# Subtractions exchanged between GpSimd and VectorE in a four-layer gated convolution with Strassen-like products

## The chip, the cores and the metric

The kernel runs on one core of one Trainium2 chip. The metric is device time in microseconds (us) of one execution. The core's engines run independently and meet only through semaphores: TensorE (matrix products), VectorE, ScalarE and GpSimd (elementwise work), and SyncE, which here issues most DMAs. In the profile they are PE, DVE, ACT, POOL and SP; PEld is TensorE's loading of weights.

## The reference

The input x has the shape (64, 16, 8, 1024), float32. Four layers follow one another, each with its own weight W (1024x1024), bias b and threshold 0.1:

```python
def layer(x, W, b, threshold):
    n = group_norm(x, groups=32)                  # over the 128 rows of a sample, 32 channels a group, eps 1e-5
    gated = n * sigmoid(n @ W.T + b)
    return x + where(abs(gated) < threshold, 0, gated)
```

So a layer is one product of 8192 rows by a 1024x1024 matrix, a normalisation before it, and a gate, a threshold and a sum behind it.

## The kernel before

**Products.** Both the normalised input and the weights are cut in 2x2 blocks, and the product of the 2x2 blocks is made with seven block products and sums of blocks in place of eight block products (the Strassen-Winograd scheme). The seven are the phases `A11_B11, A12_B21, S2_T2, S1_T1, S3_T3, S4_B22, A22_T4`. `T1` to `T4` are sums of input blocks, `S1` to `S4` sums of weight blocks. float32 is kept by splitting: each operand is a float16 high part and a float16 low part (the operand less its high part), and a product is three matmuls: high times high, low times high, high times low. ScalarE makes the high parts (line 554 for the input, 595 for the weights), and the subtractions for the low parts are the work that the change moves.

**Steps.** A layer has 8 steps, each of 1024 rows (two blocks of 512), so there are 32 steps. In a step TensorE makes 7 phases of 4 tiles of 12 matmuls, 336 in all. A step is divided in 14 slots, two to a phase; every engine has its own instruction stream, in which tables (`LOAD_SLOT`, `STAT_SLOT`, `NORM_SLOT`, `HIGH_SLOT`, `LOW_SLOT`, `T_SLOT`, ...) say in which slot a piece of work is written. Slots set the order inside an engine alone; between engines semaphores do. An engine works strictly in its order: an instruction that waits holds up all behind it.

**Around the products.** Each operand of a phase has two halves, written here as phase.0 and phase.1 (tiles of 128x1024). `n_hi` and `n_lo` have a ring of three phases. For each half of each output block VectorE adds saved products (`add_saved`, line 649), ScalarE applies the sigmoid (521), VectorE multiplies with the normalised input (688), ScalarE takes the magnitude (529), VectorE applies the threshold (695, `kept`), GpSimd issues a DMA that adds x from memory (`add`, 869), and SyncE stores the sum (373). There are eight such chains in a step; C11.0 is the first. The blocks of the next step are loaded, their statistics taken on VectorE (706 to 717), their coefficients computed on GpSimd (`coefficients`, 852 to 860), and they are normalised on ScalarE (539).

**Weights.** The weights of layer 0 are prepared ahead of step 0 and during it: `scale_piece` (912) scales them, `combine` (921 to 932, order 0 to 3) forms the sums of blocks on GpSimd in place, ScalarE makes the high part and VectorE the low part. `low_weights` works in four parts: part 0 is the two unsummed blocks, part 1 `S1` and `A22`, part 2 `S2` and `S4`, part 3 `S3`. `combine` 1 overwrites what part 0 reads and waits for it, `combine` 3 waits for part 1. The weights of layers 1 to 3 are prepared in four steps of the layer ahead, one quarter in each (the second to the fifth step of layers 0 to 2, twelve **preparation steps**); the other steps are called plain here. There the high and low parts go through one small buffer each (`split_hi`, `split_lo`), which SyncE stores to memory (385): ScalarE writes the high part of part 1 only when the two stores of the high part of part 0 have landed.

**What the change touches.** `low_part` is on VectorE (731) for four of the fourteen halves of a step and on GpSimd (875) for ten; the set `LOW_ON_POOL` says which, and there is a semaphore for each engine. `low_weights` is on VectorE (768). The eight input sums of a step, `t1` to `t4` for two halves each, are on GpSimd (886, 894, 899, 906); `t1` of the next step stands in slots 7 and 8 of a step, `t2` in slots 12 and 14, `t3` in 4 and 5, `t4` in 6 and 9. `t_a` holds T1 and then T3, `t_b` T2 and then T4, so that each sum waits until the low part that read the old contents is made.

Of the kernel before, what the change touches and what calls it, by code (L numbers as in the profile page):

```python
# [31 lines left out]
PHASES = 7  # L32
# [32 lines left out]
LOW_ON_POOL = {(A11_B11, 1), (A12_B21, 1), (S2_T2, 0), (S2_T2, 1), (S1_T1, 0), (S3_T3, 0), (S3_T3, 1), (S4_B22, 1),  # L65
               (A22_T4, 0), (A22_T4, 1)}

T1, T2, T3, T4 = range(4)
T_SLOT = {(T1, 0): -7, (T1, 1): -6, (T2, 0): -2, (T2, 1): 0, (T3, 0): 4, (T3, 1): 5, (T4, 0): 6, (T4, 1): 9}
# [7 lines left out]
def build(nc, x_dram, w_dram, b_dram, thr_dram, w_split, out_dram):  # L77
# [6 lines left out]
    with ExitStack() as ctx:  # L84
# [70 lines left out]
        lo_dve = sem("lo_dve")  # L155
        lo_pool = sem("lo_pool")
# [90 lines left out]
        def low_count(step, phase, pair):  # L247

            on_pool = (phase, pair) in LOW_ON_POOL
            order = [q for q in itertools.product(range(PHASES), range(2)) if (q in LOW_ON_POOL) == on_pool]  # L250
            return len(order) * step + order.index((phase, pair)) + 1

        def wait_low(engine, step, phase, pair):
            engine.wait_ge(lo_pool if (phase, pair) in LOW_ON_POOL else lo_dve, low_count(step, phase, pair))  # L254

# [387 lines left out]
        def _(dve):  # L643
# [84 lines left out]
            def low_part(step, phase, pair):  # L728
                dve.wait_ge(hi_ready, split_pair(step, phase, pair))
                q, rows = (PHASES * step + phase) % N_RING, slice(2 * pair, 2 * pair + 2)  # L730
                nc.vector.tensor_tensor(n_lo[:, q, rows, :], low_source(step, phase, pair), n_hi[:, q, rows, :],
                                        ALU.subtract).then_inc(lo_dve, 1)

# [23 lines left out]
            def low_weights(layer, e, part):  # L757
                n = prep_index(layer, e)
                dve.wait_ge(w_hi_ready, weights_done(layer, e, part))
                src = part_source(layer, e, part)  # L760
                if layer == 0:
                    hi, lo = w_first(e, part)(w_hi), w_first(e, part)(w_lo)
                else:
                    if part > 0:
                        dve.wait_ge(lo_stored, 16 * (7 * (n - QUARTER) + stores_until[part - 1]))
                    size = len(PART_PHASES[part])
                    hi, lo = split_hi[:, 0:size, :], split_lo[:, 0:size, :]
                nc.vector.tensor_tensor(lo, src, hi, ALU.subtract).then_inc(w_lo_ready, 1)  # L768
# [13 lines left out]
            low_part(0, A11_B11, 0)  # L782
            scale_weights(0, 2)
            scale_weights(0, 3)
            for e in range(QUARTER):
                low_weights(0, e, 0)
            spread_coef(1)
            statistics(0, 4)
            statistics(0, 5)
            aggregate(2)  # L790
            low_part(0, A12_B21, 0)
            statistics(0, 6)
            statistics(0, 7)
            aggregate(3)
            for e in range(QUARTER):
                if e % 2 == 0:
                    spread_coef(2 + e // 2)
                for part in range(1, 4):
                    low_weights(0, e, part)

            for slot in range(-SLOTS, SLOTS * steps + 2):
# [44 lines left out]
        def _(pool):  # L846
# [25 lines left out]
            def low_part(step, phase, pair):  # L872
                pool.wait_ge(hi_ready, split_pair(step, phase, pair))
                q, rows = (PHASES * step + phase) % N_RING, slice(2 * pair, 2 * pair + 2)
                nc.gpsimd.tensor_tensor(n_lo[:, q, rows, :], low_source(step, phase, pair), n_hi[:, q, rows, :],  # L875
                                        ALU.subtract).then_inc(lo_pool, 1)

            def wait_normed(step, quarter, pair):
                pool.wait_ge(normed_act, norm_count(step, quarter, pair))

            def t1(step, b):
                wait_normed(step, B11, b)
                wait_normed(step, B12, b)
                if step > 0:
                    wait_low(pool, step - 1, S3_T3, b)
                nc.gpsimd.tensor_tensor(t_a[:, 2 * b:2 * b + 2, :], normed(B12, step, b), normed(B11, step, b),  # L886
                                        ALU.subtract).then_inc(t_ready[T1], 1)

            def t2(step, b):
                wait_normed(step, B22, b)  # L890
                if step > 0:
                    wait_low(pool, step - 1, A22_T4, b)
                pool.wait_ge(t_ready[T1], t_count(step, b))
                nc.gpsimd.tensor_tensor(t_b[:, 2 * b:2 * b + 2, :], normed(B22, step, b), t_a[:, 2 * b:2 * b + 2, :],  # L894
                                        ALU.subtract).then_inc(t_ready[T2], 1)

            def t3(step, b):
                wait_low(pool, step, S1_T1, b)
                nc.gpsimd.tensor_tensor(t_a[:, 2 * b:2 * b + 2, :], normed(B22, step, b), normed(B12, step, b),
                                        ALU.subtract).then_inc(t_ready[T3], 1)  # L900

            def t4(step, b):
                wait_normed(step, B21, b)
                wait_low(pool, step, S2_T2, b)
                rows = t_b[:, 2 * b:2 * b + 2, :]
                nc.gpsimd.tensor_tensor(rows, normed(B21, step, b), rows, ALU.subtract).then_inc(t_ready[T4], 1)

            def scale_piece(layer, e, h):
# [4 lines left out]
                    .then_inc(scaled_pieces, 1)  # L913

# [30 lines left out]
            for e in range(QUARTER):  # L945
                scale_piece(0, e, 0)
                scale_piece(0, e, 1)
                if e == 1:
                    low_part(0, A11_B11, 1)
            low_part(0, A12_B21, 1)  # L950
            for e in range(QUARTER):
                if e < 2:
                    coefficients(2 + e)
                for order in range(4):
                    combine(0, e, order)
            for slot in range(-SLOTS, SLOTS * steps + 2):
                step, r = divmod(slot, SLOTS)
                prep = prep_of(step)
                for split in splits_of(slot, LOW_SLOT):
                    if split[1:] in LOW_ON_POOL:  # L960
                        low_part(*split)
                for at, (t, b) in in_slot(slot, T_SLOT, 0):
                    if t == T1:
                        t1(at, b)
                    if t == T2:
                        t2(at, b)
                    if t == T3:
                        t3(at, b)
                    if t == T4:
                        t4(at, b)  # L970
# [45 lines left out]
```

## Time and profile before

| what | value |
|---|---|
| median of 3 runs | 2568.3 us (2563.14 to 2573.93) |
| the profiled execution | 2567.93 us |
| its span, first to last instruction | 2566.4 us |
| busy: PE, DVE, ACT, POOL | 2367.4, 2045.3, 1991.7, 1937.0 us |
| mean granted clock of TensorE | 0.982 of full speed |

A row of a timeline gives the start of an instruction, its duration (which includes time that it stands at the engine's head and can't go on), engine, line and operation, and in brackets how long the engine was idle before it and who ended that. A row of windows gives the busy time of every engine in a stretch. `x1` behind a row counts merged instructions.

### The profile page before, as it was taken

Reading aid. Unit: us, or ns where it says so; the run is one execution under the profiler, and the core shown is the slowest. Engines: PE = TensorE matmul, PEld = TensorE weight load, DVE = VectorE, ACT = ScalarE, POOL = GpSimd, SP = SyncE. Lnnn points to the kernel's source line nnn. Section 1 sums busy time; section 2 is a strip of 40 time slices with the busy share of each in tenths; the row PEclk is TensorE's granted clock in tenths of the full one; section 3 lists DMA queues with packets and bytes.
Section 4 is the critical chain, followed back from the end, with each engine's and each line's share of the span. In section 5 each row is a group of like instructions: output and inputs, shape, how many; then the busy total and the mean of one; then the engine's idle time right before and its main releaser. Section 6 shows DMA issues by size and latency. Waiting matters only on the chain. (4 is left out here: it accounts for less than half of the span.)

```text
span 2566.4 us, 32764 instructions
## 1 busy us (share of the span) xinstructions
PE 2367.4 (92%) x10816; PEld 1060.5 (41%) x10816; DVE 2045.3 (80%) x2660; ACT 1991.7 (78%) x3458; POOL 1937.0 (75%) x1446
## 2 busy tenths in 40 slices
PE   4498898999999889999999998899999999999997
PEld 2143343344444334344444443344444444444443
DVE  5688898887778888887877898888787877777864
ACT  5887777788778777788888777778878887779873
POOL 4977877787777678777777877887777777777773
PEclk9699999999999999999999999999999999999998
DMA  4367577766877666877687777568778766677645
GB/s 148 97 167 183 155 211 184 180 181 154 246 221 203 187 169 165 211 171 193 170 243 193 195 194 203 156 179 206 175 196 253 184 161 158 175 195 193 163 113 131
DMA packets 244202, 465.64 MB, mean 181 GB/s; under 512 B 16448, under 2 KB 37952, under 8 KB 244032
## 3 DMA queue, kind: packets, MB, share of 16 engines
q1 hardware_dynamic: 174400, 329.32, 37.7%
q0 software_dynamic: 69632, 134.23, 31.4%
q8 instruction: 85, 1.39, 0.2%
q14 instruction: 85, 0.70, 0.1%
HBM read 307.25 MB, written 156.24 MB: 181 GB/s over the span
## 5 line engine op out<-in xcount | busy, mean ns | idle before, releaser
L450 PE MATMUL banks<-n_hi,w_hi 128*128 128x512 f16 x3584 | 1368.2, 382 | 132.5 <-POOL n_lo L875 81.4
L450 PE MATMUL banks<-n_lo,w_hi 128*128 128x512 f16 x3584 | 1366.8, 381 | 0.0
L450 PE MATMUL banks<-n_hi,w_lo 128*128 128x512 f16 x3584 | 1366.7, 381 | 0.0
L539 ACT ACTIVATE n<-xs,coef 128x128 f32<-128x128 f32 x2048 | 848.9, 497 | 12.7 <-DVE coef L724 12.7
L450 PEld LDWEIGHTS banks<-n_hi,w_hi 128*128 128x128 f16 x3584 | 352.2, 98 | 586.5 <-POOL n_lo L875 112.4
L521 ACT ACTIVATE banks<-banks,bias,z_scale 128x512 f32<-128x512 f32 x512 | 361.5, 742 | 277.7 <-DVE banks L649 273.8
L450 PEld LDWEIGHTS banks<-n_hi,w_lo 128*128 128x128 f16 x3584 | 352.6, 98 | 428.8 <-issue 10.4
L450 PEld LDWEIGHTS banks<-n_lo,w_hi 128*128 128x128 f16 x3584 | 352.5, 98 | 417.9 <-issue 9.1
L869 POOL DMA_DIRECT2D gated<-out_t x192 | 237.8, 1239 | 251.6 <-DVE gated L695 249.5
L695 DVE SCALAR_TENSOR_TENSOR gated<-banks,threshold,gated 128x1024 f32<-128x1024 f32 x256 | 328.4, 1283 | 92.2 <-ACT banks L529 88.9
L529 ACT ACTIVATE banks<-gated 128x1024 f32<-128x1024 f32 x256 | 260.9, 1019 | 152.1 <-DVE gated L688 152.1
L706 DVE BATCH_NORM_STATS2 stats<-xs 128x6 f32<-128x256 f32 x1024 | 353.9, 414 | 17.0 <-DMA xs<-x_t 12.4
L875 POOL TENSOR_TENSOR n_lo<-t_b,n_hi 128x1024 f16<-128x1024 f32 x128 | 309.6, 2419 | 55.7 <-ACT n_hi L554 55.7
L688 DVE SCALAR_TENSOR_TENSOR gated<-banks,n 128x1024 f32<-128x1024 f32 x256 | 308.1, 1203 | 27.3 <-ACT banks L521 15.9
L875 POOL TENSOR_TENSOR n_lo<-n,n_hi 128x1024 f16<-128x1024 f32 x96 | 245.7, 2559 | 17.3 <-ACT n_hi L554 17.3
L768 DVE TENSOR_TENSOR split_lo<-landed,split_hi 128x1024 f16<-128x1024 f32 (+1 forms) x48 | 191.9, 3997 | 82.0 <-ACT split_hi L595 70.7
L875 POOL TENSOR_TENSOR n_lo<-t_a,n_hi 128x1024 f16<-128x1024 f32 x96 | 232.9, 2426 | 0.0
L649 DVE TENSOR_TENSOR banks<-u_sum,banks 128x1024 f32<-128x1024 f32 x128 | 156.2, 1220 | 64.6 <-PE banks L450 64.6
L554 ACT ACTIVATE n_hi<-n 128x1024 f16<-128x1024 f32 x192 | 201.5, 1050 | 2.8 <-PE banks L450 2.7
L649 DVE TENSOR_TENSOR u_sum<-u_sum,banks 128x1024 f32<-128x1024 f32 x128 | 155.4, 1214 | 57.4 <-PE banks L450 57.4
L894 POOL TENSOR_TENSOR t_b<-n,t_a 128x1024 f32<-128x1024 f32 x64 | 150.5, 2351 | 35.0 <-ACT n L539 35.0
L886 POOL TENSOR_TENSOR t_a<-n 128x1024 f32<-128x1024 f32 x64 | 170.5, 2665 | 0.2
(75 smaller groups left out, 1847.4 us busy)
## 6 DMA issues: line engine op xcount, KB each, us to landing
out_t<-gated SPq DMA_DIRECT2D x256, 512.0 KB, 5.8
xs<-out_t SPq DMA_DIRECT2D x192, 512.0 KB, 5.6
gated<-out_t POOLq DMA_DIRECT2D x192, 512.0 KB, 7.1
xs<-x_t SPq DMA_DIRECT2D x64, 512.0 KB, 5.3
gated<-x_t POOLq DMA_DIRECT2D x64, 512.0 KB, 7.3
landed<-w_t SPq DMA_DIRECT2D x26, 512.0 KB, 5.7
w_split<-split_hi SPq DMA_DIRECT2D x84, 128.0 KB, 5.2
w_split<-split_lo SPq DMA_DIRECT2D x84, 128.0 KB, 2.2
```

The costliest lines, as they stand in the source:

```text
L450: last = nc.tensor.matmul(banks[:, bank(step, phase, e // 2).start + e % 2, :], w[:, phase, e, k * P:(k + 1) * P], n[:, quarter, k, :], st ...
L521: last = nc.scalar.activation(z, z, ACT.Sigmoid, bias=bias[:, layer, QUARTER * half + e:QUARTER * half + e + 1], scale=z_scale[:, layer, h ...
L529: nc.scalar.activation(z_of(step, post), gated[:, n % GATED_RING, :, :], ACT.Abs).then_inc(magnitudes, 1)
L539: last = nc.scalar.activation(of_sample(to, s), of_sample(src, s), ACT.Identity, scale=coef[:, b % 2, 0, col:col + 1], bias=coef[:, b % 2, ...
L554: nc.scalar.activation(n_hi[:, q % N_RING, 2 * pair:2 * pair + 2, :], src, ACT.Copy).then_inc(hi_ready, 1)
L649: nc.vector.tensor_tensor(product if to is None else to[:, rows, :], saved[:, rows, :], product, ALU.add).then_inc(ready, 1)
L688: nc.vector.scalar_tensor_tensor(out=gated[:, n % GATED_RING, :, :], in0=z_of(step, post), scalar=1.0 / X_SCALE, in1=normed(post_quarter(p ...
L695: nc.vector.scalar_tensor_tensor(out=gated[:, n % GATED_RING, :, :], in0=z_of(step, post), scalar=threshold[:, layer:layer + 1], in1=gated ...
L706: last = nc.vector.bn_stats(stats[:, :, col:col + 2].rearrange("p v s -> p s v"), half)
L768: nc.vector.tensor_tensor(lo, src, hi, ALU.subtract).then_inc(w_lo_ready, 1)
L869: nc.gpsimd.dma_start(gated[:, r, :, :], src[blk + c, chunk:chunk + 2].rearrange("a p n -> p a n"), accum_op=ALU.add).then_inc(summed[r], 16)
L875: nc.gpsimd.tensor_tensor(n_lo[:, q, rows, :], low_source(step, phase, pair), n_hi[:, q, rows, :], ALU.subtract).then_inc(lo_pool, 1)
```

## The change

The eight input sums `t1` to `t4` move from GpSimd's stream to VectorE's, each at its old slot, except T4.1 which moves from slot 9 to slot 8. All fourteen `low_part` of a step and all `low_weights` are now on GpSimd; `LOW_ON_POOL` is gone and one semaphore, `lo_ready`, counts low parts. The operations themselves, their tiles and types are the same. In a slot VectorE has the input sums behind its product sums, `keep` and the spreading of coefficients, and ahead of statistics and `gating`; GpSimd has low parts first, then the `add`, coefficients, scaling, `combine`, and `low_weights` last. Ahead of step 0 GpSimd's order becomes: scaling of two quarters, low parts of A11_B11, the other two quarters, `low_weights` part 0 of all quarters, coefficients, low parts of A12_B21, and then for each quarter combine 0, part 1, combine 1, combine 2, part 2, combine 3, part 3.

```diff
-LOW_ON_POOL = {(A11_B11, 1), (A12_B21, 1), (S2_T2, 0), (S2_T2, 1), (S1_T1, 0), (S3_T3, 0), (S3_T3, 1), (S4_B22, 1),
-               (A22_T4, 0), (A22_T4, 1)}
-T_SLOT = {..., (T3, 0): 4, (T3, 1): 5, (T4, 0): 6, (T4, 1): 9}
+T_SLOT = {..., (T3, 0): 4, (T3, 1): 5, (T4, 0): 6, (T4, 1): 8}
...
 # VectorE, in each slot
-                for split in splits_of(slot, LOW_SLOT):
-                    if split[1:] not in LOW_ON_POOL:
-                        low_part(*split)
+                for at, (t, b) in in_slot(slot, T_SLOT, 0):
+                    (t1, t2, t3, t4)[t](at, b)            # written out as four ifs
...
-                if prep:
-                    for part, at in enumerate(LOW_WEIGHT_SLOT):
-                        if r == at:
-                            low_weights(*prep, part)
...
 # GpSimd, ahead of step 0
+            low_part(0, A11_B11, 0)
+            low_part(0, A11_B11, 1)
+            for e in range(2, QUARTER):
+                scale_piece(0, e, 0)
+                scale_piece(0, e, 1)
+            for e in range(QUARTER):
+                low_weights(0, e, 0)
+            coefficients(2)
+            coefficients(3)
+            low_part(0, A12_B21, 0)
             low_part(0, A12_B21, 1)
             for e in range(QUARTER):
-                if e < 2:
-                    coefficients(2 + e)
-                for order in range(4):
-                    combine(0, e, order)
+                combine(0, e, 0)
+                low_weights(0, e, 1)
+                combine(0, e, 1)
+                combine(0, e, 2)
+                low_weights(0, e, 2)
+                combine(0, e, 3)
+                low_weights(0, e, 3)
 # GpSimd, in each slot
                 for split in splits_of(slot, LOW_SLOT):
-                    if split[1:] in LOW_ON_POOL:
-                        low_part(*split)
-                for at, (t, b) in in_slot(slot, T_SLOT, 0):
-                    ...
+                    low_part(*split)
...
+                    for part, at in enumerate(LOW_WEIGHT_SLOT):
+                        if r == at:
+                            low_weights(*prep, part)
```

## Rows read from the trace of the kernel before

**Rows 1.** The page, part 1: busy time, share and instructions of each engine.

```profile
PE 2367.4 (92%) x10816; PEld 1060.5 (41%) x10816; DVE 2045.3 (80%) x2660; ACT 1991.7 (78%) x3458; POOL 1937.0 (75%) x1446
```

**Rows 2.** Windows: from:to us, length, busy time (instructions) by engine, clock, DMA.

```profile
0.00:159.30 159.30, 84.22 (x354) 37.91 (x355) 101.66 (x173) 110.11 (x201) 106.35 (x92) 0.87 0.40 122
...
159.30:495.90 336.60, 301.33 (x1362) 132.70 (x1360) 288.01 (x347) 253.79 (x440) 258.28 (x190) 0.98 0.70 182
787.10:1124.10 337.00, 303.66 (x1362) 133.52 (x1361) 290.10 (x347) 253.78 (x440) 257.38 (x190) 0.97 0.69 182
1415.30:1750.20 334.90, 299.89 (x1361) 132.27 (x1360) 288.80 (x347) 253.85 (x440) 258.31 (x190) 0.99 0.71 184
...
1124.10:1197.80 73.70, 72.72 (x338) 32.83 (x337) 62.01 (x84) 64.72 (x116) 59.57 (x46) 1.00 0.73 180
642.10:714.60 72.50, 72.50 (x337) 32.86 (x336) 56.39 (x78) 59.34 (x105) 55.71 (x43) 1.00 0.88 252
```

**Rows 3.** Waits over the span: who waited for whom, us, times, longest.

```profile
PE banks L450 <- POOL n_lo L875: 81.4, 59, 4.5
```

**Rows 4.** Lines 731, 768, 875, 899: durations in ns, least/median/most.

```profile
L731 DVE TENSOR_TENSOR n_lo<-n,n_hi x96: 1210/1574/3030, 27.3 to 2519.3; 128x1024 f16<-128x1024 f32 x96
L731 DVE TENSOR_TENSOR n_lo<-t_a,n_hi x32: 1180/1183/1725, 112.2 to 2499.7; 128x1024 f16<-128x1024 f32 x32
...
L768 DVE TENSOR_TENSOR split_lo<-landed,split_hi x48: 1310/2425/9544, 192.1 to 1742.8; 128x1024 f16<-128x1024 f32 x36, 128x512 f16<-128x512 f32 x12
...
L875 POOL TENSOR_TENSOR n_lo<-t_a,n_hi x96: 2117/2560/3039, 106.1 to 2510.5; 128x1024 f16<-128x1024 f32 x96
...
L899 POOL TENSOR_TENSOR t_a<-n x64: 2349/2388/2784, 109.7 to 2501.1; 128x1024 f32<-128x1024 f32 x64
```

**Rows 5.** Timeline of TensorE, second preparation step of layer 1: first S3 wait.

```profile
918.06 0.39 PE L450 MATMUL banks<-n_hi,w_hi 128*128 128x512 f16 x1 [0.87 <-POOL n_lo L875]
```

**Rows 6.** VectorE in that step: C11.0's sum, its threshold, a weight's low part.

```profile
891.53 1.21 DVE L649 TENSOR_TENSOR banks<-u_sum,banks 128x1024 f32<-128x1024 f32 x1
...
897.68 1.28 DVE L695 SCALAR_TENSOR_TENSOR gated<-banks,threshold,gated 128x1024 f32<-128x1024 f32 x1 [0.41 <-ACT banks L529]
...
904.99 9.51 DVE L768 TENSOR_TENSOR split_lo<-landed,split_hi 128x1024 f16<-128x1024 f32 x1
```

**Rows 7.** GpSimd in that step: C11.0's add, combine 1, low part of S3.1.

```profile
902.96 1.23 POOL L869 DMA_DIRECT2D gated<-out_t  x1
...
914.65 1.27 POOL L925 TENSOR_TENSOR landed<-landed 128x512 f32<-128x512 f32 x1 [1.24 <-DVE split_lo L768]
915.88 2.13 POOL L875 TENSOR_TENSOR n_lo<-t_a,n_hi 128x1024 f16<-128x1024 f32 x1
```

**Rows 8.** SyncE in that step: store of C11.0's sum, stores of part 0.

```profile
909.05 0.37 SPq L373 DMA_DIRECT2D out_t<-gated  x1
909.46 1.98 SPq L385 DMA_DIRECT2D w_split<-split_hi  x2
```

**Rows 9.** ScalarE in that step: high part of part 1.

```profile
915.61 1.06 ACT L595 ACTIVATE split_hi<-landed 128x1024 f16<-128x1024 f32 x1 [3.58 <-DMA w_split<-split_hi]
```

**Rows 10.** GpSimd in step 0: low part of A12.1, first combine.

```profile
53.95 2.12 POOL L875 TENSOR_TENSOR n_lo<-n,n_hi 128x1024 f16<-128x1024 f32 x1 [11.19 <-ACT n_hi L554]
...
57.50 1.26 POOL L921 TENSOR_TENSOR landed<-landed 128x512 f32<-128x512 f32 x1
```

**Rows 11.** ScalarE in step 0: high parts of weights, two normalisations, saving a product.

```profile
62.35 1.06 ACT L595 ACTIVATE w_hi<-landed 128x1024 f16<-128x1024 f32 x1 [2.50 <-POOL landed L928]
63.58 0.63 ACT L595 ACTIVATE w_hi<-landed 128x512 f16<-128x512 f32 x1 [0.17 <-POOL landed L932]
64.11 3.23 ACT L539 ACTIVATE n<-xs,coef 128x128 f32<-128x128 f32 x8
...
93.08 1.00 ACT L508 ACTIVATE u_sum<-banks 128x1024 f32<-128x1024 f32 x1
```

**Rows 12.** TensorE in step 0: first matmul of phase S2_T2.

```profile
102.73 0.59 PE L450 MATMUL banks<-n_hi,w_hi 128*128 128x512 f16 x1 [37.37 <-issue]
```

More of the change, by code:

```diff
@@ L154, in build @@
         hi_ready = sem("hi_ready")
-        lo_dve = sem("lo_dve")
-        lo_pool = sem("lo_pool")
+        lo_ready = sem("lo_ready")
         x_loaded = [sem(f"x_loaded{r}") for r in range(X_RING)]
@@ L245, in in_slot @@
                     for entry, at in table.items() if SLOTS * step + at == slot]
[L247 to L251, printed above, removed]
         def wait_low(engine, step, phase, pair):
-            engine.wait_ge(lo_pool if (phase, pair) in LOW_ON_POOL else lo_dve, low_count(step, phase, pair))
+            engine.wait_ge(lo_ready, split_pair(step, phase, pair))
         def low_source(step, phase, pair):
@@ L726, in spread_coef @@
                     .then_inc(spread, 1)
[L728 to L732, printed above, removed]
             def scale_weights(layer, e):
@@ L755, in scale_weights, with wait_normed, t1, t2 @@
                                         ALU.mult).then_inc(z_scales, 1)
[L757 to L768, printed above, removed]
+            def wait_normed(step, quarter, pair):
+                dve.wait_ge(normed_act, norm_count(step, quarter, pair))
+            def t1(step, b):
+                wait_normed(step, B11, b)
+                wait_normed(step, B12, b)
+                if step > 0:
+                    wait_low(dve, step - 1, S3_T3, b)
+                nc.vector.tensor_tensor(t_a[:, 2 * b:2 * b + 2, :], normed(B12, step, b), normed(B11, step, b),
+                                        ALU.subtract).then_inc(t_ready[T1], 1)
+            def t2(step, b):
+                wait_normed(step, B22, b)
+                if step > 0:
+                    wait_low(dve, step - 1, A22_T4, b)
+                dve.wait_ge(t_ready[T1], t_count(step, b))
+                nc.vector.tensor_tensor(t_b[:, 2 * b:2 * b + 2, :], normed(B22, step, b), t_a[:, 2 * b:2 * b + 2, :],
+                                        ALU.subtract).then_inc(t_ready[T2], 1)
+            def t3(step, b):
+                wait_low(dve, step, S1_T1, b)
+                nc.vector.tensor_tensor(t_a[:, 2 * b:2 * b + 2, :], normed(B22, step, b), normed(B12, step, b),
+                                        ALU.subtract).then_inc(t_ready[T3], 1)
+            def t4(step, b):
+                wait_normed(step, B21, b)
+                wait_low(dve, step, S2_T2, b)
+                rows = t_b[:, 2 * b:2 * b + 2, :]
+                nc.vector.tensor_tensor(rows, normed(B21, step, b), rows, ALU.subtract).then_inc(t_ready[T4], 1)
             nc.vector.memset(minus_half[:], -0.5).then_inc(constants, 1)
@@ L781, in _ @@
             scale_weights(0, 1)
-            low_part(0, A11_B11, 0)
             scale_weights(0, 2)
             scale_weights(0, 3)
-            for e in range(QUARTER):
-                low_weights(0, e, 0)
             spread_coef(1)
[L788 to L799, printed above, removed]
+            for j in range(4, 8):
+                statistics(0, j)
+                if j % 2 == 1:
+                    aggregate(j // 2)
+            spread_coef(2)
+            spread_coef(3)
             for slot in range(-SLOTS, SLOTS * steps + 2):
@@ L875, in low_part @@
                 nc.gpsimd.tensor_tensor(n_lo[:, q, rows, :], low_source(step, phase, pair), n_hi[:, q, rows, :],
[L876 to L906, printed above, removed]
+                                        ALU.subtract).then_inc(lo_ready, 1)
             def scale_piece(layer, e, h):
```

34 lines of the change are left out of this document (22 added, 12 removed).

## The prediction

> **What bounds the kernel now.** I read the busy table first: TensorE has 92% of the span, so the question is where it stands idle [rows 1]. The windows by step answer it. A plain step takes 72.50 us and TensorE is busy for all of it: whatever VectorE and GpSimd do there costs nothing as long as they keep ahead [rows 2]. The twelve preparation steps take 1008.5 us (336.6 + 337.0 + 334.9), 84.0 each, with TensorE busy 75.4 of them (301.33 + 303.66 + 299.89, by 12); 75.4 against 72.5 is the weights' sums and the stretches of slow clock (granted 0.97 to 0.99). The step after each group takes 73.7. And 159.3 us pass before step 1 begins, with TensorE busy for 84.22 [rows 2]. So there are two places to win or lose: some 8.6 us in each preparation step, and the start.
>
> The waits say for whom TensorE stands there: GpSimd's low parts, 81.4 us in 59 waits [rows 3]. The timelines of one preparation step show why. VectorE's low part of a weight, part 0, is at its engine's head from 904.99 for 9.51 us [rows 6], where the same kind of operation takes 1.18 undisturbed [rows 4]. GpSimd meanwhile runs instruction after instruction and stops at 913.41 (914.65 less the idle 1.24 ahead of combine 1) because it waits for that same low part [rows 7]; VectorE is through at 914.50, 1.09 after GpSimd fell idle, just one such operation. The two engines hold each other: VectorE can't get in beside GpSimd's tensor operations, GpSimd then waits for VectorE, and the low part of S3.1, in order behind combine 1, ends at 918.01, where TensorE asked for it at 917.19 (918.06 less 0.87) [rows 5, 7]. VectorE comes out some 8 us late and the rest of the step follows it.
>
> **The change part by part.** *Plain steps.* GpSimd loses eight sums at 2.39 (median) and gains four low parts at about 2.12, the shortest: its 55.7 us become 45 [rows 2, 4]. VectorE loses four low parts (median 1.18 to 1.57) and gains eight sums. The trace has no float32 sum of two SBUF tiles on VectorE; the nearest row is its low part, 1.18 alone and 3.03 at the most beside GpSimd [rows 4]. I take 1.5, near the median of the longer form: 56.4 - 6 + 12 = 62 of 72.5 us. At 3.0 each it would be 74, over the step, at 1.18 it is 60. TensorE covers this at nothing; where the cover goes (3.0 each) a plain step would lose 2 us, and I hold that for unlikely, since GpSimd has become emptier and most sums find it idle.
>
> *Preparation steps, what goes.* The 9.51 on VectorE and the three shorter low parts of weights go, and combine 1 no longer waits for another engine. T3 is ready earlier (1.5 on VectorE in place of 2.39).
>
> *Preparation steps, what is late next.* GpSimd now has in order: low S3.0, combine 1, low part of the weights part 1, low S3.1. Part 1 needs its high part, which ScalarE writes only when the stores of part 0 have landed. This chain does not shorten. VectorE begins C11.0's sum at 891.53 and its threshold at 897.68 [rows 6]; GpSimd issues the add at 902.96, behind T3.0, and the low part of S1.1 that takes T3.0's place ahead of it costs 2.12 against 2.37 [rows 4, 7]; SyncE stores the sum at 909.05 and behind it part 0 at 909.46 [rows 8]; they land and ScalarE writes the high part of part 1 from 915.61 to 916.67, after 3.58 idle [rows 9]. Then come, all on GpSimd, the low part of part 1 (2.13), which VectorE did until now, and the low part of S3.1 (2.13) [rows 4, 7]: 916.67 + 4.26 = 920.9. TensorE wants it at 917.19 [rows 5], so it waits 3.8 us where it waited 0.87. What stands behind the wait on GpSimd: low S3.1, coefficients, low S4.0, combine 2, low S4.1; who waits is TensorE, and VectorE, whose T1.1 of the next step needs t_a free, that is low S3.1. VectorE has nothing urgent there until the first half of S3 is multiplied, so I cost that at nothing; if it isn't covered, the price is in the second rival.
>
> Behind it things get better. After low S3.1 (920.9) GpSimd needs coefficients (about 1.5), low S4.0 (2.1), combine 2 (1.3), low S4.1 (2.1): 927.9, with two VectorE sums of 1.1 in between 930; TensorE asks for S4.1 a phase (72.5 / 7 = 10.4) after S3.1, at 917.2 + 3.8 + 10.4 = 931.4. So no wait at S4.1, and at A22.1 I leave 0.4 for the waits by which GpSimd stands at parts 2 and 3. Sum per preparation step: 75.4 + 3.8 + 0.4 = 79.6 against 84.0, that is 12 x 4.4 = 53 us less. Bounds: 75.4 if the chain through memory is hidden after all (12 x 8.6 = 104 less); 86 if VectorE's sums are held as long as its weights' low part was (24 more). I take 79.6, since each of its terms is a row. The step after each group loses its 1.1 (73.7 to 72.6): 3.3.
>
> *The start.* In step 0 GpSimd now makes everything in a row. For one quarter: combine 0 (1.26), wait for ScalarE's high part (1.06 + 0.1), low part (2.12), combine 1 and 2 (2.5), high part (1.16), low part (2.12), combine 3 (1.26), a half-size high part (0.73), a half-size low part (1.1, half of 2.12): 13.4 us; from the second on ScalarE's normalisations (3.23 behind each quarter) add 0.75 [rows 4, 10, 11]. Four quarters: 56 us. They begin where they did, behind the low part of A12.1, which ends at 56.07 [rows 10], so the last low part ends at about 112.6, its high part at 111.5. ScalarE then normalises the last pair (3.23), saves the first product (1.00) and makes S2.0's high part (1.05); GpSimd's low part takes 2.12: 119. TensorE began S2 at 102.73 [rows 11, 12]. The start costs 16 us more. Bounds: 8, if half of the serial waits overlap, and 20, with contention as in the longer rows of line 875 (3.04).
>
> Sum, against the profiled execution of 2567.93 (its span of 2566.4 and 1.5 around it): 2567.9 - 53 - 3 + 16 = **2528 us**. The median of the runs is 2568.3, 0.4 off, so it stands for that too.
>
> *A rule weighed.* The low part on VectorE took from 1.18 to 3.03 beside GpSimd, the upper end being 1.85 more than alone and less than one GpSimd operation of 2.35 [rows 4]; but 9.51 once in each preparation step, through several GpSimd operations [rows 6, 7]. The Trainium skill, "SBUF — State Buffer", section "Who interferes with whom", says that a VectorE instruction with two SBUF inputs and a GpSimd instruction that reads SBUF exclude each other, and that the later one blocks until the first finishes. The short rows agree with that; the 9.51 goes beyond it. By the rule alone no sum waits over about 2.4 us and the sum above stands; by the long row the second rival is open.
>
> **The rivals.** (1) *The chain through memory hides itself*: with VectorE no longer late, the add of C11.0 is issued or lands sooner and low S3.1 is in time. For it: GpSimd is less held up ahead of the add. Against: the add, 6.1 to the store and 6.2 to the landing are set by DMA, and the add stood behind one tensor operation before and does so again [rows 7 to 9]. Time: 75.4 per preparation step, 2568 - 104 - 3 + 16 = 2477.
>
> (2) *VectorE starved, slower*: T1.1 of the next step and T4.1 come free just as GpSimd starts its run of coefficients, low S4.0, combine 2, low S4.1 (7 us). If VectorE gets in only when GpSimd falls idle, as in the 9.51 row, S3's first sum is 5 us late, the gate behind it, the high part of part 2, GpSimd's low part of it, and with that A22.1; T3.1 starved in the same way adds 1.2. Price 6.2 in each of twelve steps, 74: 2528 + 74 = 2602. It decides from about 3.3 us per step, where the forecast's gain is gone. Against it: the shorter waits end at a GpSimd operation's end, and coefficients leave gaps.
>
> (3) *GpSimd held by parts 2 and 3*: low A22.0 stands behind part 2, whose high part ScalarE makes only behind C22.0's gate. 3 us more per preparation step: 2528 + 36 = 2564, no change. For it: four new waits in GpSimd's stream. Against: from S3's first half to A22.1 TensorE has more than a phase and a half of work, 16 us.
>
> (4) *Only the sides change*: the same count of two-input operations share one way to SBUF, so they take as long together, and preparation steps stay at 84.0; with the start 2568 + 16 = 2584. For it: in such a step 22 of them on GpSimd and 8 on VectorE as before. Against: the step's loss came from a mutual wait, not from the sum of the work (GpSimd idle in a quarter of the time [rows 2]). The Trainium skill, "Perfetto Trace Analysis", section "Optimizing Scalar/DVE Operations", warns that shifting work between these two engines might not help, because they share a read port; that would be this rival, and the 9.51 is its best witness.
>
> **How the numbers follow.** Forecast 54%, its own range 2495 to 2555 (77.5 to 81.5 per preparation step, start 8 to 20). Rival 1 13%, rival 2 11%, rival 3 13%, rival 4 9%. A measurement of this kernel can tell about 0.5%, 13 us. Faster by more: forecast and rival 1, 67%; within it: rival 3, 13%; slower: rivals 2 and 4, 20%. The range, from rival 1 to just past rival 4: 2476 to 2586.
>
> **What would show it.** Right: no VectorE operation of 9 us; plain steps still 72.5; preparation steps near 79.6, the longest TensorE wait at S3.1 with GpSimd's low weights ahead of it, themselves released by ScalarE; S2 of step 0 beginning at about 119. Wrong: input sums on VectorE of over 4 us (rival 2); waits at A22.1 of several us (rival 3); preparation steps at 84 (rival 4); plain steps over 73; a start that keeps its 159 us.

## The result and the profile after

The changed kernel takes 2591.9 us (median; 2588.9 to 2598.8) against 2568.6 for the kernel before on the same chip: ratio 1.0095, 95% interval 1.0064 to 1.0126. It is slower by 23 us; the forecast was 2528, 40 us faster. The profiled execution took 2589.3 us, its span is 2587.7, 21.3 longer than before.

The busy table of the changed kernel, in the form of [rows 1]:

```profile
PE 2384.7 (92%) x10816; PEld 1074.5 (42%) x10816; DVE 2148.8 (83%) x2724; ACT 1993.8 (77%) x3458; POOL 1718.8 (66%) x1382
```

GpSimd gave up 218 us of work, VectorE took on 104, and TensorE is no better off. Where the time went is in the windows, with the columns of [rows 2]: the start up to step 1, the three groups of four preparation steps, and (third row) three plain steps.

```profile
0.00:176.00 176.00, 83.40 (x353) 37.78 (x354) 87.38 (x163) 109.95 (x200) 113.17 (x102) 0.84 0.37 111
176.00:514.10 338.10, 307.78 (x1361) 137.43 (x1360) 283.99 (x351) 257.19 (x446) 247.08 (x191) 0.94 0.68 180
586.60:804.20 217.60, 217.60 (x1010) 98.65 (x1009) 192.44 (x250) 180.16 (x317) 139.08 (x116) 1.00 0.77 211
804.20:1141.90 337.70, 307.58 (x1361) 137.38 (x1360) 284.40 (x352) 257.49 (x447) 246.99 (x191) 0.94 0.69 181
1432.00:1773.60 341.60, 308.13 (x1362) 137.53 (x1361) 284.80 (x351) 257.16 (x446) 246.58 (x190) 0.94 0.68 179
```

- Start: 176.0 where it was 159.3 [rows 2], 16.7 more.
- Preparation steps: 338.1 + 337.7 + 341.6 = 1017.4 where it was 1008.5, 8.9 more: 84.8 each, TensorE busy 77.0 of them (923.5 by 12) and idle 7.8. Before it was 84.0, busy 75.4, idle 8.6. So the idle time hardly fell, and the busy time grew: the granted clock is 0.94 where it was 0.97 to 0.99.
- The step after each group takes 72.5 (514.1 to 586.6) where it took 73.7: 3.5 less in three. Plain steps are unchanged, 72.5, TensorE busy throughout.

16.7 + 8.9 - 3.5 = 22.1, of 21.3. TensorE's waits, over the span (columns of [rows 3]):

```profile
PE banks L440 <- POOL n_lo L869: 112.8, 15, 52.0
PE banks L451 <- issue: 34.5, 9, 5.4
```

One wait of the first row is the start (52.0) and two short ones stand ahead of S2 (2.4); the other 58.4 are 4.9 us at S3 in each of the twelve preparation steps. The second row stands ahead of the weights' sums at the start of the 2nd to 4th preparation step of each group, 3.8 each. That wait is not new: in the kernel before it was 17.1 us over the span, in ten steps:

```profile
PE banks L461 <- ACT u_sum L508: 14.8, 8, 1.9
PE banks L461 <- issue: 2.3, 2, 1.5
```

The wait at S3, in the first preparation step of the second group: GpSimd, then VectorE, SyncE, ScalarE and TensorE (start, length, engine, line, operation).

```profile
833.16 1.23 POOL L863 DMA_DIRECT2D gated<-out_t  x1
834.00 1.70 POOL L898 TENSOR_TENSOR landed<-landed 128x512 f32<-128x512 f32 x1
835.23 1.63 POOL L863 DMA_DIRECT2D gated<-out_t  x1
836.00 3.01 POOL L890 TENSOR_TENSOR split_lo<-landed,split_hi 128x1024 f16<-128x1024 f32 x1
838.10 3.00 POOL L869 TENSOR_TENSOR n_lo<-t_a,n_hi 128x1024 f16<-128x1024 f32 x1
840.18 2.12 POOL L902 TENSOR_TENSOR landed<-landed 128x512 f32<-128x512 f32 x1
848.70 2.65 POOL L890 TENSOR_TENSOR split_lo<-landed,split_hi 128x1024 f16<-128x1024 f32 x1 [6.39 <-ACT split_hi L585]
851.30 2.13 POOL L869 TENSOR_TENSOR n_lo<-t_a,n_hi 128x1024 f16<-128x1024 f32 x1
...
834.14 9.26 DVE L762 TENSOR_TENSOR t_a<-n 128x1024 f32<-128x1024 f32 x1
...
839.78 1.35 SPq L375 DMA_DIRECT2D w_split<-split_hi  x2
...
843.43 1.06 ACT L544 ACTIVATE n_hi<-t_a 128x1024 f16<-128x1024 f32 x1 [7.96 <-DVE t_a L762]
...
847.56 1.06 ACT L585 ACTIVATE split_hi<-landed 128x1024 f16<-128x1024 f32 x1
...
853.49 0.61 PE L440 MATMUL banks<-n_hi,w_hi 128*128 128x512 f16 x1 [5.87 <-POOL n_lo L869]
```

Read it from the bottom. TensorE waits 5.87 us for the low part of S3.1, which ends at 853.43. That stands behind the weights' low part 1, which waits 6.39 for ScalarE's high part (847.56). The last thing to make ScalarE late is not the stores of part 0, as the forecast had it: it stood 7.96 us for the high part of S3.1, because T3.1 on VectorE, L762, stood from 834.14 for 9.26 us, where such a sum takes 1.2. Normalisations, 3.3 us, stand next in ScalarE's order and came ahead of the high part of part 1. The stores are close behind, though: they landed at 844.12 (the later was issued at 840.30 and took 3.8), so that without T3.1's stand the high part could have begun 3.4 us sooner, and the wait would have been about 2.4 (an estimate from these rows).

T3.1's 9.26 is the 9.51 of the kernel before [rows 6] over again, in the same place behind C11.0's add, on another operation. The GpSimd operations that follow one another there without a pause are called its row below. T3.1 came in after combine 1, when GpSimd fell idle at 842.30: 843.40 is 1.10 later, about the length of one sum.

The stand costs twice, as the windows of S3 show (before its first matmul, and after it): after it TensorE works part of the phase at the lower of its two clocks (1.2 of 2.4 GHz; mean granted clock 0.81), with matmuls recorded at 0.63 us where they took 0.38.

```profile
846.40:853.40 7.00, 1.22 (x6) 0.37 (x4) 6.86 (x11) 7.00 (x15) 4.70 (x3) 0.81 0.71 228
853.40:864.80 11.40, 11.31 (x43) 4.71 (x44) 7.29 (x11) 6.02 (x13) 8.50 (x8) 0.81 0.18 45
```

The second wait, at the start of the next step: SyncE's issues, then VectorE, ScalarE and TensorE.

```profile
881.03 1.31 SPq L367 DMA_DIRECT2D landed<-w_t  x2
882.44 0.45 SPq L353 DMA_DIRECT2D xs<-out_t  x1
882.93 0.58 SPq L363 DMA_DIRECT2D out_t<-gated  x1
...
895.64 1.23 DVE L678 SCALAR_TENSOR_TENSOR gated<-banks,n 128x1024 f32<-128x1024 f32 x1 [4.19 <-DMA out_t<-gated]
...
896.90 1.03 ACT L519 ACTIVATE banks<-gated 128x1024 f32<-128x1024 f32 x1 [3.63 <-DVE gated L678]
897.86 1.01 ACT L498 ACTIVATE u_sum<-banks 128x1024 f32<-128x1024 f32 x1
...
898.97 1.19 PE L451 MATMUL banks<-identity,w_sum 128*128 128x128 f32 x4 [3.13 <-issue]
```

The store of C22.1 is issued at 882.93 behind the loads of the next weights, and frees its buffer only at 895.6; VectorE's gating of C21.1 waits for that buffer, ScalarE's magnitude for the gating, and the save of the first product, which TensorE's bank needs, stands behind the magnitude.

### The profile page after: what moved, and what is told of

Same layout as the page of the kernel before. It is cut to its first block and busy times, and to the rows that moved or that the text cites. A ratio compares the mean times of both kernels' runs of the same rounds, so it can differ in the third digit from the quotient of the medians.

```text
span 2587.7 us, 32764 instructions
## 1 busy us (share of the span) xinstructions
PE 2384.7 (92%) x10816; PEld 1074.5 (42%) x10816; DVE 2148.8 (83%) x2724; ACT 1993.8 (77%) x3458; POOL 1718.8 (66%) x1382
## 3 DMA queue, kind: packets, MB, share of 16 engines
q0 software_dynamic: 69632, 134.23, 30.9%
## 5 line engine op out<-in xcount | busy, mean ns | idle before, releaser
L869 POOL TENSOR_TENSOR n_lo<-n,n_hi 128x1024 f16<-128x1024 f32 x192 | 456.7, 2385 | 4.0 <-ACT n_hi L544 4.0
L696 DVE BATCH_NORM_STATS2 stats<-xs 128x6 f32<-128x256 f32 x1024 | 354.0, 415 | 22.9 <-DMA xs<-x_t 13.2
L869 POOL TENSOR_TENSOR n_lo<-t_b,n_hi 128x1024 f16<-128x1024 f32 x128 | 297.8, 2331 | 110.3 <-ACT n_hi L544 110.3
L869 POOL TENSOR_TENSOR n_lo<-t_a,n_hi 128x1024 f16<-128x1024 f32 x128 | 293.4, 2372 | 2.2 <-ACT n_hi L544 2.2
L544 ACT ACTIVATE n_hi<-t_a 128x1024 f16<-128x1024 f32 x128 | 134.6, 1052 | 98.8 <-DVE t_a L762 98.8
L890 POOL TENSOR_TENSOR split_lo<-landed,split_hi 128x1024 f16<-128x1024 f32 (+1 forms) x48 | 107.5, 2239 | 136.2 <-ACT split_hi L585 136.2
L846 POOL TENSOR_TENSOR group_stats<-group_stats,eps 128x1 f32<-128x1 f32 x128 | 50.5, 395 | 196.8 <-DVE group_stats L707 196.0
```

The lines of the kernel that those rows point to most:

```text
L544: nc.scalar.activation(n_hi[:, q % N_RING, 2 * pair:2 * pair + 2, :], src, ACT.Copy).then_inc(hi_ready, 1)
L696: last = nc.vector.bn_stats(stats[:, :, col:col + 2].rearrange("p v s -> p s v"), half)
L890: nc.gpsimd.tensor_tensor(lo, src, hi, ALU.subtract).then_inc(w_lo_ready, 1)
```

## The experiments

Ratios are to the kernel before on the same chip, with the 95% interval. "Per preparation step" is the three groups' length by 12, as above (84.0 before, 84.8 after).

**e1, combine 0 ahead of the add** (it breaks GpSimd's row as T3.1 arrives)

```diff
+                if prep and r == COMBINE_SLOT[0]:
+                    combine(*prep, 0)
                 if post:
                     add(*post)
```

> Combine 0 of a preparation step is issued ahead of C11.0's add, so that no tensor operation of GpSimd follows the add directly when T3.1 comes up on VectorE. Theory A (behind an add that GpSimd issues, its operations overlap and VectorE's two-input operations get in only when GpSimd pauses): the 9.26 us of T3.1 fall to under 2.5 us in all twelve preparation steps, ScalarE no longer waits 8 us for it, and TensorE's wait at S3.1 falls from 5.9 to about 3 us (what is left is the chain through memory); steady preparation steps 85.3 to about 82.5, total about 2560. Rival B (the order on GpSimd alone, low weights part 1 ahead of low S3.1, makes S3.1 late): T3.1 may shorten, but the wait at S3.1 stays within 1 us of 5.9 and the total near 2592.

Measured: 2559.1 us, 0.9969 [0.9953, 0.9985], 82.3 per preparation step. One step, VectorE's T3.1 and T4.0, ScalarE's high part 1, TensorE at S3.1:

```profile
822.41 1.27 DVE L762 TENSOR_TENSOR t_a<-n 128x1024 f32<-128x1024 f32 x1
...
826.56 5.02 DVE L769 TENSOR_TENSOR t_b<-n,t_b 128x1024 f32<-128x1024 f32 x1
...
833.42 1.06 ACT L585 ACTIVATE split_hi<-landed 128x1024 f16<-128x1024 f32 x1 [5.49 <-issue]
...
838.83 0.39 PE L440 MATMUL banks<-n_hi,w_hi 128*128 128x512 f16 x1 [2.02 <-POOL n_lo L869]
```

T3.1 is through before the row and takes 1.27; the next sum that meets the row, T4.0, is held instead, 5.02, where there is slack. High part 1 now starts 0.07 us after the stores of part 0 have landed (833.35): here the chain through memory that the forecast had costed sets S3.1, with 2.0 us in this step and 2.7 in the mean of the twelve (31.8 by 12), where 3.8 were forecast.

**e2, T3.1 back on GpSimd**

```diff
-                    if t == T3:
+                    if t == T3 and b == 0:
                         t3(at, b)
```

(and `t3(at, 1)` on GpSimd ahead of the add)

> T3.1 alone goes back to GpSimd, ahead of C11.1's add. Theory A: no VectorE operation over 4 us is left, ScalarE has high S3.1 some 5 us earlier, the high part of the weights' part 1 starts when the stores have landed, S3.1's wait falls from 5.9 to 2 or 3 us; preparation steps about 82, total about 2560. Rival B: S3.1's wait stays at about 5.9, GpSimd has one operation of 2.35 more in the step, total 2592 or more.

Measured: 2581.0 us, 1.0045 [1.003, 1.006], 84.1 per preparation step. The total missed. With T3.1 gone, T4.0 meets the row at once and is held longer than in e1:

```profile
833.40 7.41 DVE L769 TENSOR_TENSOR t_b<-n,t_b 128x1024 f32<-128x1024 f32 x1
...
841.75 1.06 ACT L585 ACTIVATE split_hi<-landed 128x1024 f16<-128x1024 f32 x1 [4.42 <-issue]
```

So the row is the cause of the stand and not the operation that it happens to hold; taking the victim away hands its place to the next. The wait at S3 is another matter: it fell to 3.9 a step only (46.7 by 12), and the second line shows why in this step. ScalarE's high part 1 begins as the stores of part 0's high part land (841.68), and GpSimd's low part 1 as those of its low part land (843.99), so the chain through memory sets S3.1 here too. That T4.0's stand cost anything is not shown.

**e3, part 1 of the weights' low part behind the low part of S3.1**

```diff
-LOW_WEIGHT_SLOT = [5, 6, 9, 11]
+LOW_WEIGHT_SLOT = [5, 7, 9, 11]
```

> The low weights of part 1 (and their stores) go from slot 6 to slot 7, behind low S3.1; T3.1 stays on VectorE and is held up as before. Rival B: TensorE's wait at S3.1 vanishes (high S3.1 is ready at 844.5 of the third layer-1 trace, low S3.1 then at 846.6, asked for at 847.6), preparation steps fall by about 6 us, total about 2520. Theory A alone (what VectorE loses in 9.26 us delays the rest): the wait at S3.1 becomes small but waits of several us appear at S4.1 or A22.1, and the total falls by less than 30 us.

Measured: 2551.5 us, 0.9939 [0.9922, 0.9957], 81.7 per preparation step. T3.1 is still held 8.6 to 9.3, and yet no wait is left at S3: the stand makes one there only with part 1 ahead of the low part of S3.1. The waits for low parts moved to S4 (53.3 us in the twelve steps) and S2 (6.4), because part 1 stands behind the coefficients and pushes the low part of S4.0 back. The waits ahead of the weights' sums fall from 34.5 to 11.1 us. So S3.1's wait vanished, as rival B had it, and waits came up at S4, as theory A had it; the total fell by 40 us, between their two (some 70 and under 30).

**e4, the weights' loads made small** (64 of 1024 columns are loaded in layers 1 to 3; the rest of those weights is left out)

```diff
-                sp.dma_start(flat(landing(layer, e, h)), w_dram[layer, e + QUARTER * h])\
+                size = chunks * P if layer == 0 else 64
+                sp.dma_start(flat(landing(layer, e, h))[:, 0:size], w_dram[layer, e + QUARTER * h][:, 0:size])\
```

> The loads of the weights of layers 1 to 3 move 64 of 1024 columns (the rest of the weights is then old data: part of the computation is left out). Theory C (the loads of the next quarter of weights, issued with three loads of x at the end of a preparation step, delay the store of C22.1 to 12 us, so that VectorE's gating of C21.1, ScalarE's saving of the first product and the weights' sums on TensorE are late): TensorE's wait ahead of the weights' sums (3 to 4.3 us, and the slow clock behind it) vanishes in the nine preparation steps that follow another, phases A11 and A12 fall from 15.3 and 12.4 to about 11 and 10.4 us, preparation steps from 85.3 to about 79, total about 2535. Rival D (VectorE and ScalarE are late there by their own work): the wait stays within 1 us, total near 2590.

Measured: 2551.6 us, 0.9937 [0.9923, 0.9952], 81.6 per preparation step. The wait at the start of a step is gone (0.2 us over the span where it was 34.5), so it does not arise without the weights' loads. They are not its only condition: e3 keeps them and has a third of the wait, e12 keeps them and has none. The total is 17 us over the 2535 expected, since the steps that start in time only wait longer at S3 (67.5 us, where it was 58.4).

**e5, the first layer's low parts of weights back on VectorE**

```diff
+            for e in range(QUARTER):
+                low_weights(0, e, 0)
             spread_coef(1)
```

(on VectorE, parts 1 to 3 likewise; taken out on GpSimd)

> Only the low parts of the first layer's weights go back to VectorE; all else is as in the changed kernel. If the later start is what GpSimd's serial row costs, step 1 begins some 16 us sooner (near 160 instead of 176.0) and the time is 2576. Rival: the row is set by the chain from engine to engine, whoever does the low parts; then step 1 begins at 170 or later and the time is 2586 to 2592. Preparation steps stay at 84.8 in both.

Measured: 2580.1 us (2576 expected), 1.0049 [1.0034, 1.0064]; step 1 begins at 162.0, 14.0 of the 16.7 us earlier, and preparation steps are as in the changed kernel (85.0). GpSimd's serial row was the price of the start.

**e6, without the addition of the layer's input; e11, a copy by SyncE in its place; e12, the same copy by GpSimd.** In the changed kernel GpSimd issues a DMA that adds the layer's input onto the gated sum. e6 leaves it out. e11 has SyncE load the same bytes into the same tile without adding; e12 has GpSimd do that. None of the three forms that sum.

e12, on GpSimd:

```diff
-                nc.gpsimd.dma_start(gated[:, r, :, :], src[blk + c, chunk:chunk + 2].rearrange("a p n -> p a n"),
-                                    accum_op=ALU.add).then_inc(summed[r], 16)
+                nc.gpsimd.dma_start(gated[:, r, :, :], src[blk + c, chunk:chunk + 2].rearrange("a p n -> p a n"))\
+                    .then_inc(summed[r], 16)
```

e11, the copy on SyncE, two slots behind the sum, in place of the one on GpSimd:

```diff
+                sp.wait_ge(kept, n + 1)
+                sp.dma_start(gated[:, r, :, :], src[blk + c, chunk:chunk + 2].rearrange("a p n -> p a n"))\
+                    .then_inc(summed[r], 16)
```

e6, no copy at all; SyncE's store waits for VectorE's threshold:

```diff
-                sp.wait_ge(summed[r], 16 * (n // GATED_RING + 1))
+                sp.wait_ge(kept, n + 1)
```

> The addition of the layer's input to the gated sum (the DMA that GpSimd issues) is left out, so the output lacks it, and the store waits for VectorE's threshold instead. Theory: GpSimd's operations shut VectorE out only in a row that follows such a DMA; then T3.1 takes 1.2 to 3.2 us in all twelve preparation steps instead of 8.4 to 9.3. Rival: any row of GpSimd operations without a pause does it; then T3.1, or the next sum behind it, still stands over 6 us. The total says little, since the stores come some 6 us sooner too.

> The changed kernel, with each addition of the layer's input replaced by a plain copy of the same input into the same tile, issued by SyncE (so the sum itself is left out; the bytes loaded stay). It keeps the traffic and takes only GpSimd's issue away. Theory: GpSimd's rows shut VectorE out only behind its own DMA issue: T3.1 takes 1.2 to 3.2 us, preparation steps fall by some 5 us or more. Rival: traffic and the late store were what the run without the addition removed: T3.1 stays over 6 us and preparation steps at 84 to 85.

> As the run in which SyncE copied the layer's input over the gated sum, but GpSimd issues the copy, where the addition was issued (the sum itself is left out again). It tells the issue from the accumulation. If GpSimd's issue is what shuts VectorE out, T3.1 stands 8 to 9 us again in all twelve preparation steps, S3 waits as in the changed kernel, and the time is 2560 to 2590. Rival: the accumulating transfer itself does it; then T3.1 takes 1.2 to 3.2 us and the time is near 2449.

Measured, one run each: e6 2438.3, e11 2449.0, e12 2507.1 us. Step 1 begins at 173.4 to 175.0 in all three, so the difference is in the preparation steps. The windows of the second group (four steps) of e6, of e11 and of e12:

```profile
755.30:1047.20 291.90, 291.90 (x1362) 133.62 (x1361) 260.17 (x355) 258.14 (x450) 222.55 (x160) 1.00 0.48 150
```

```profile
758.10:1051.20 293.10, 292.58 (x1361) 133.23 (x1360) 256.42 (x355) 258.69 (x450) 219.43 (x160) 1.00 0.63 209
```

```profile
774.50:1088.70 314.20, 299.44 (x1361) 134.71 (x1360) 276.19 (x355) 257.99 (x450) 237.58 (x193) 0.98 0.59 193
```

That is 73.0, 73.3 and 78.6 us for a step, and 84.4 in the changed kernel. In e11 the engines do the same work as there and the same bytes are loaded (465.6 MB moved in both), and TensorE's waits are all but gone (1.7 us in the twelve steps). The durations in ns of T3, both halves (least/median/most), in e11 and in e12:

```profile
L774 DVE TENSOR_TENSOR t_a<-n x64: 1181/1214/1421, 129.3 to 2389.1; 128x1024 f32<-128x1024 f32 x64
```

```profile
L762 DVE TENSOR_TENSOR t_a<-n x64: 1179/1212/7134, 129.2 to 2446.8; 128x1024 f32<-128x1024 f32 x64
```

In e11 T3.1 does meet GpSimd's row, between combine 0 and the weights' low part 0, and comes in after the one operation that is running; GpSimd then waits for it (3.14 where this operation takes 2.1):

```profile
786.63 1.29 POOL L906 TENSOR_TENSOR landed<-landed 128x512 f32<-128x512 f32 x1
787.86 3.14 POOL L898 TENSOR_TENSOR split_lo<-landed,split_hi 128x1024 f16<-128x1024 f32 x1
...
787.60 1.42 DVE L774 TENSOR_TENSOR t_a<-n 128x1024 f32<-128x1024 f32 x1
```

In e12 it stands behind the issue through three tensor operations and a second issue, and comes in when the third ends:

```profile
808.18 2.13 POOL L869 TENSOR_TENSOR n_lo<-t_a,n_hi 128x1024 f16<-128x1024 f32 x1
810.27 2.27 POOL L902 TENSOR_TENSOR landed<-landed 128x512 f32<-128x512 f32 x1
...
804.27 7.13 DVE L762 TENSOR_TENSOR t_a<-n 128x1024 f32<-128x1024 f32 x1
```

So the 11 us that a step of the changed kernel and one of e11 differ by have two halves. *GpSimd's issue* (e12 less e11) costs 5.3 us a step: T3.1 stands 7.1 us in eleven of twelve preparation steps and S3 waits again (40.6 us in those steps), by the theory that was to be tested. With the issuer the copy's slot and queue change too. *The accumulation* (the changed kernel less e12) costs 5.9: with it gone the wait at the start of a step is gone. The DMA queues, as share of the 16 engines' span, fit that: first the changed kernel's software queue, then e12's.

```profile
q0 software_dynamic: 69632, 134.23, 30.9%
```

```profile
q0 software_dynamic: 36864, 134.23, 17.6%
```

The same 134 MB, accumulated, hold the engines 1.8 times as long (30.9% of 2587.7 us against 17.6% of 2505.5). That this is how the accumulation makes the wait is argued, not shown. e12 missed both times that were expected, 2560 to 2590 and near 2449: it lies between, so neither the issue nor the accumulation does it alone.

**e9, only the exchange of sums and low parts of rows; all low parts of the weights stay on VectorE**

```diff
+                if prep:
+                    for part, at in enumerate(LOW_WEIGHT_SLOT):
+                        if r == at:
+                            low_weights(*prep, part)
                 if post:
                     gating(*post)
```

(on VectorE; taken out on GpSimd, the first layer's too)

> One half of the change: sums and low parts of the rows change engines, all low parts of the weights stay on VectorE. If the row behind the adds is what costs, GpSimd pauses sooner here (combine 1 waits for VectorE's low part, which stands behind T3.1), so T3.1 is held some 5 us and the low part of part 0 little; preparation steps about 83 to 84, start near 160, time 2560 to 2572. Rival: the two halves are independent, the exchange by itself is what lost 9 us in the preparation steps and the start is as before: 2575 or more.

Measured: 2556.9 us, 0.9955 [0.9939, 0.9972]: faster than before, and 35 us faster than the whole change. The windows, of the start and of the first group:

```profile
0.00:162.80 162.80, 85.38 (x354) 38.17 (x355) 108.54 (x179) 110.05 (x201) 90.84 (x86) 0.86 0.40 120
162.80:493.90 331.10, 298.88 (x1362) 132.69 (x1361) 285.39 (x363) 253.25 (x440) 217.33 (x174) 0.99 0.70 185
```

The three groups take 994.5, 14.0 less than before. T3.1 is held 6.0 us here in all twelve steps, since GpSimd stops sooner (combine 1 waits for VectorE). The weights' half of the change therefore lost what the exchange had won: 13.2 at the start and 22.9 in the preparation steps.

**e7, e1 and e3 together, part 1 ahead of the coefficients; e8, e7 with e5; e10, e8 with the weights' load one slot later**

```diff
 e7, GpSimd:
+                if prep and r == LOW_WEIGHT_SLOT[1]:
+                    low_weights(*prep, 1)
                 for at, b in placed(slot, AGGREGATE_SLOT):
                     coefficients(BATCHES * at + b)
 e10, SyncE:
-                if prep and r == LOW_WEIGHT_SLOT[-1] + 1:
+                if prep and r == LOW_WEIGHT_SLOT[-1] + 2:
```

> Combine 0 ahead of the add (T3.1 gets in), part 1 of the weights' low part behind the low part of S3.1 and ahead of the coefficients. If the two causes found in S3 are all there is, S3 and S4 lose their waits, preparation steps fall to about 79 (75.4 and some 3.5 at their start) and the time is 2522. Rival: the two engines' work in these steps takes the same sum however ordered, and a wait comes up at another place: 2545 or more, as with either edit alone.

> The kernel before this one and the first layer's low parts of weights on VectorE together. If the two places add up, 16 us less than that kernel: 2506. Rival: 2530 to 2550, where the orders only move the wait.

> The best version so far (2513) with the load of the next weights issued one slot later, behind the store of C22.1 instead of ahead of it. If that store lands late because the 1 MB of weights is ahead of it, it lands some 6 us after its issue instead of 14.8, the wait at the start of the 2nd to 4th preparation step (5.6 us) falls under 1.5, and the time is 2513 - 9 x 4.5 = 2472. Rival: the same bytes pass in the same stretch and something else lands as late (the weights themselves, or the sums read back): 2500 or more.

Measured: e7 2527.0, 0.9842 [0.9823, 0.986]; e8 2513.0, 0.979 [0.9776, 0.9805]; e10 2507.2, 0.9754 [0.9729, 0.978]. e7 and e8 came within 7 us of what was expected: the two causes in S3 and the start add up. A step takes 79.5 in both. In e8 GpSimd's row still holds a sum, but one with slack, T4.0:

```profile
802.33 7.45 DVE L782 TENSOR_TENSOR t_b<-n,t_b 128x1024 f32<-128x1024 f32 x1
```

e10 missed its 2472: here its rival was right. TensorE's wait at the start of a step, in e8 (first row) and in e10:

```profile
PE banks L451 <- issue: 39.1, 10, 5.7
```

```profile
PE banks L451 <- ACT u_sum L498: 40.3, 9, 5.5
```

The same wait with another last link. VectorE waits less for the stores (14.8 us over the span where it was 61.9), but the weights of these nine steps land 13.0 us after their issue (median) where it was 8.1, ScalarE waits for them in order, and the save of the first product stands behind the sums that it takes of them. The little that e10 gained on e8 (5.8 us, where their intervals touch) lies in the first step of each group.

## Why the prediction was wrong

- **The start: right.** +16 forecast, +16.7 measured; S2 of step 0 was to begin at 119 and began at 119.00, behind the row that was forecast (its terms add up to an end at 111.9, not the 112.6 written there; it ended at 112.94):

```profile
119.00 0.59 PE L440 MATMUL banks<-n_hi,w_hi 128*128 128x512 f16 x1 [51.96 <-POOL n_lo L869]
```

- **Plain steps and the step after a group: right.** VectorE is busy 64.1 us of a plain step (62 forecast), GpSimd 46.4 (45), at no cost; the step after a group gave back 3.5 in three (3.3). There are no waits at S4.1 or A22.1, as forecast: rival 3 fell.
- **Wrong: "I take 1.5" for a sum on VectorE.** This is the step that failed. It holds for most sums, but T3.1 is the one that meets the row behind C11.0's add, and it takes 8.4 to 9.3 us in every preparation step. The forecast took the 9.51 for a mutual wait that goes when GpSimd no longer waits for VectorE. e11 and e12 show that it belongs to GpSimd's row behind its own DMA issue, whichever sum arrives.
- **The wait at S3.1: its kind right, its cause only in part.** TensorE does wait there behind GpSimd's low part 1, released by ScalarE; 4.9 us where 3.8 were forecast. The last link is T3.1 and not the stores; with T3.1 through (e1) the chain through memory leaves 2.7. So, by e1, that chain was costed 1.1 too high and T3.1's 2.2 were left out; 1.1 a step is the difference.
- **Wrong: 0.4 for the rest of a step.** 2.9 measured (34.5 by 12), at the start of the 2nd to 4th step, which no term of the sum had, though the trace of the kernel before has 1.4 a step there (17.1 by 12). Also 75.4 of busy time was taken from before, and is 77.0: TensorE comes out of each of the 21 stands at the lower clock. The three together, 1.1 + 2.5 + 1.6 = 5.2 a step, are 62 us of the error of 64 (2591.9 - 2528).
- **The rivals.** The second, VectorE starved, came nearest: its time, 2602, and its kind were right, its place not: it put 5 of its 6.2 us on T1.1 and T4.1 and 1.2 on T3.1, where the whole stand fell. That its time came so near is partly luck, since two of the three terms above are not in it. The range ended at 2586, short of this rival's own time and of what was measured. The fourth gave 84.0 a step and 2584, and 84.8 were measured; but e9, e8 and e11 do 82.9, 79.5 and 73.3 with the same exchange, so the sum of the work doesn't set it.
- **The rule.** By the Trainium skill, "SBUF — State Buffer", section "Who interferes with whom", the later of a VectorE instruction with two SBUF inputs and a GpSimd instruction that reads SBUF blocks until the first finishes, so that a sum would wait for one GpSimd operation. That is what e6 and e11 show: no such operation of VectorE takes over 3.15 us there. Behind a GpSimd DMA issue it waited through several, four tensor operations and a second issue in the changed kernel, and the measurement decides. The forecast had both rows before it and costed by the short one.

## What to carry to other kernels

When a long stand of one instruction is to be removed, ask which instruction will arrive at its place next, since it was the row on the other engine and not the instruction that made it; then either break that row or see that what meets it has slack. Split a change in its halves before judging it: here one half won 11 us and the other lost 35. A wait at the start of a stage can be set by the transfers that the stage before piles up, and moving one of them only changes which lands last.

## What the hardware showed that was not expected

- A VectorE operation with two SBUF inputs that meets GpSimd tensor operations takes turns with them, 3.15 us at the most, as long as GpSimd issues no DMA (e6, e11). Behind a DMA that GpSimd issues it is shut out: up to 9.3 us behind accumulating ones, 7.1 behind plain ones of the same bytes. How long goes by the row: in a plain step of the changed kernel, with two operations behind the add, T4.0 takes 2.8 us; in the last step, with four, 7.1. Behind the accumulating ones GpSimd's records also overlap (3.01 and 3.00 long, 2.1 apart).
- Accumulating DMAs took 1.8 times the time of the 16 DMA engines that plain ones of the same size took (800 us and 441 for 134 MB).
- What ends the exclusion is open: in the changed kernel VectorE came in when GpSimd fell idle, in e12 between two operations that followed each other at once. Why T3.1 was not held in the first preparation step of e12 is open too. Nor is it known how much the kernel before would gain from e7's order alone, which was not tried.
